# Second-order linear attention over 16 heads: from all pairs of token tiles to a running state

## The edit

Only the own tile of each query tile still goes by scores. All earlier tiles are kept as a state of features by values, which each tile but the last of a step adds to. The 17 values [1, x/2] are multiplied with one another cyclically, 9 partners each, which is 153 features: 126 in a main part for each head and 27 (padded to 32) in a rest part, which 4 heads share. VectorE makes the features of the queries, GpSimd those of the keys, both with tokens in partitions. TensorE turns the query features (4 + 1 transposes a tile), ScalarE brings them out of PSUM with weights 1 and 2. TensorE adds the update to a PSUM bank, and ScalarE copies all of it (128 x 390) to SBUF for the next tile. The front stage projects q, k and the values with tokens in partitions for the first batch only; the second batch's 24 projections stand in the middle of the attention stage, after tile 31 of 64. The loops over the steps are unrolled; Wo is loaded once; the prefix sums and the copy of the values on GpSimd are gone.

TensorE, for each of 64 tiles n:

```diff
-                    for k, (j, i) in enumerate(UNITS):
-                        if i == 0:
-                            pe.wait_ge(y_out, tiles + j + 1)
...
-                        if k + NS < NU:
-                            scores(step, units, side, k + NS)
...
-                        for h in range(HG):
-                            for r in range(0, P, HALF):
-                                last = pe.matmul(y_bank[j % 2][r:r + HALF, h * NV:(h + 1) * NV], a[:, h, r:r + HALF],
-                                                 v_now[:, side, i, h, :],
-                                                 start=(j == 0 and h == 0), stop=(i == j), skip_group_check=True)
-                        last.then_inc(weighed, 1)
+                for n in range(ALL):
+                    s_, j, hg = place(n)
+                    update(n)
+                    own_tile(n)
+                    earlier_tiles(n)
+                    turn_features(n + 1)
+                    turn_y(n - 1)
+                    if n + 2 < ALL:
+                        scores(n + 2)
+                    if j in (5, 6):
+                        output(2 * s_, j - 5)
+                    if j in (1, 2):
+                        output(2 * s_ - 1, j - 1)
+                    if n == ALL // B - 1:
...
+                        for v in range(UNITS_B):
+                            if v >= 4:
+                                tokens_taken(pe, 1, v - 4)
+                            project_tokens(pe, 1, v, token_bank[v % 4])
```

Its new parts:

```diff
+                def own_tile(n):
+                    pe.wait_ge(masked, n + 1)
+                    at_least(pe, y_out, n)
+                    for h in range(HG):
+                        for r in range(0, P, HALF):
+                            last = pe.matmul(y_of(h)[r:r + HALF], sq_diag[:, n % 2, h, r:r + HALF],
+                                             values[:, j, hg * HG + h, :],
...
+                def earlier_tiles(n):
+                    pe.wait_ge(f_main_out, i)
+                    pe.wait_ge(state_out, keys_with(n - 1))
+                    for h in range(HG):
+                        for r in range(0, P, HALF):
+                            pe.matmul(y_of(h)[r:r + HALF], f_main[:, side, h, r:r + HALF], st[:, h, :],
+                                      start=False, stop=False, skip_group_check=True)
+                    pe.wait_ge(f_rest_out, i)
+                    for r in range(0, P, HALF):
+                        for p in range(PAIR):
+                            rows = slice(p * HALF, (p + 1) * HALF)
+                            last = pe.matmul(bank[r:r + HALF, 2 + p, 0:PAIR * NV], f_rest[rows, side, r:r + HALF],
+                                             st[rows, HG:HG + PAIR, :].rearrange("p h e -> p (h e)"),
+                                             start=False, stop=True, skip_group_check=True)
...
+                def update(n):
+                    pe.wait_ge(fk_in, made + 1)
+                    at_least(pe, state_out, made)
+                    for h in range(HG):
+                        for r in range(0, P, HALF):
+                            pe.matmul(state_bank[r:r + HALF, h * NV:(h + 1) * NV],
+                                      feat_k[:, made % 2, h, r:r + HALF], values[:, j, hg * HG + h, :],
...
+                    for h in range(HG):
+                        at = (HG + h % PAIR) * NV
+                        last = pe.matmul(state_bank[REST * h:REST * (h + 1), at:at + NV],
+                                         rest_k[:, made % 2, h, :], values[:, j, hg * HG + h, :],
```

ScalarE and VectorE, for each tile:

```diff
+                for n in range(ALL):
+                    take_state(n)
+                    take_main(n + 1)
+                    take_rest(n + 1)
+                    copy_y(n - 1)
+                    square(n + 2)
...
+                for n in range(ALL):
+                    s_, j, hg = place(n)
+                    mask_own(n + 1)
+                    last = n == ALL // B - 1
+                    if not last:
+                        query_features(n + 2)
+                    if j == 7:
+                        add_heads(2 * s_)
+                    if j == 3 and s_:
+                        add_heads(2 * s_ - 1)
+                    normalise_tile(n)
```

The features, on VectorE for queries and on GpSimd for keys:

```diff
+        def features(eng, main, rest_, x, done):
+            lead = [list(d) for d in x.ap][:-1]
+            for out, (lo, hi) in zip((main, rest_), PARTS_OF):
+                own = x[:, :, lo:hi].unsqueeze(3).to_broadcast([P, HG, hi - lo, REACH])
+                reach = bass.AP(tensor=x.tensor, offset=x.offset + lo, ap=[*lead, [1, hi - lo], [1, REACH]])
+                out = out[:, :, 0:(hi - lo) * REACH].rearrange("p h (i d) -> p h i d", d=REACH)
+                last = eng.tensor_tensor(out, own, reach, ALU.mult)
+            last.then_inc(done, 1)
```

More of the change, by code:

```diff
@@ L53, in shape_constants @@
     mean = np.full((P, P), 1.0 / D, np.float32)
-    ones = np.ones((P, P), np.float32)
     m, n = np.arange(P)[:, None], np.arange(P)[None, :]
     causal = (m <= n).astype(np.float32)
-    square = np.stack([ident, ident - mean, mean, ones, causal], axis=1)
+    weight = np.full((P, P), 2.0, np.float32)
+    weight[9::9, 0] = 1.0
+    for h in range(HG):
+        weight[32 * h:32 * h + 27:9, 1] = 1.0
+    square = np.stack([ident, ident - mean, mean, weight, causal], axis=1)
     q, k = np.arange(WIN)[:, None], np.arange(WIN)[None, :]
@@ L107, in build @@
         identB = sb("identB", [P, P], BF16)
-        ident, centre, mean, ones, causal = (square[:, k, :] for k in range(5))
+        ident, centre, mean, weight, causal = (square[:, k, :] for k in range(5))
         cols = sb("cols", [P, COLS])
@@ L420, in _ @@
                     start["set_constants"](pool)
[L421 to L425, removed]
+                    pool.memset(values[:, :, :, AV:NV], 1.0).then_inc(ones_in, 1)
+                    for at in (0, XF):
+                        pool.memset(x_ext[:, :, :, :, at:at + 1], 1.0).then_inc(ones_in, 1)
+                    for t in range(NT):
+                        wrap(pool, 0, t)
                 @block.tensor
@@ L478, in _ @@
                         at_least(dve, p3_done, u - 1)
-                        dve.tensor_tensor(rest[:, u % 2, :], ps[u % 4][:, :], part[:, u % 4, 0, (u // 4) % 2, :],
+                        dve.tensor_tensor(rest[:, u % 2, :], ps[u % 4], part[:, u % 4, 0, (u // 4) % 2, :],
                                           ALU.subtract).then_inc(r1_done, 1)
@@ L483, in _ @@
                         if u % 2:
-                            take_values(dve, u, ps[4 + u % 4][:, :], v_by_dve)
+                            take_tokens(dve, 0, u, ps[4 + u % 4])
                     third(NQK - 1)
[L486 to L492, removed]
+                    for v in range(NQK + 1, UNITS_B, 2):
+                        take_tokens(dve, 0, v, ps[4 + v % 4])
+        wo = s("a_wo", [P, AH * AV // P, D])
+        feat_q = s("feat_q", [P, 2, HG, P])
+        feat_k = s("feat_k", [P, 2, HG, P])
+        rest_q = s("rest_q", [P, 2, HG, REST])
+        rest_k = s("rest_k", [P, 2, HG, REST])
+        f_main = s("f_main", [P, 2, HG, P])
+        f_rest = s("f_rest", [P, 2, P])
+        state = s("state", [P, 2, HG + PAIR, NV])
+        sq = s("sq", [P, 2, HG, P])
         sq_diag = s("sq_diag", [P, 2, HG, P])
@@ L513, in _ @@
+                gather(sp, 1)
                 start["load_tables"](sp)
-                with sp.Fori(1, NIT) as it:
-                    sp.wait_ge(heads_out, it * 2 + 2)
+                for it in range(2, NIT):
+                    sp.wait_ge(scored, (it - 1) * NT)
                     gather(sp, it)
-                    load_wo(it)
             @block.gpsimd
             def _(pool):
[L521 to L545, removed]
-                        prefix_sums(step, side)
+                def key_features(n):
+                    s_, j, hg = place(n)
+                    if j == NT - 1:
+                        return
+                    b = s_ // NHG
+                    pool.wait_ge(x_wrapped, b * NT + j + 1)
+                    made = keys_with(n) - 1
+                    at_least(pool, updated, made - 1)
+                    x = x_ext[:, j, 1, hg * HG:(hg + 1) * HG, :]
+                    features(pool, feat_k[:, made % 2], rest_k[:, made % 2], x, fk_in)
@@ L547, in _ @@
+                for feat in (feat_q, feat_k):
+                    pool.memset(feat[:, :, :, XM * REACH:P], 0.0).then_inc(pads_in, 1)
+                for feat in (rest_q, rest_k):
+                    pool.memset(feat[:, :, :, (XF - XM) * REACH:REST], 0.0).then_inc(pads_in, 1)
+                for n in range(ALL):
+                    if n == ALL // B:
+                        for t in range(NT):
+                            wrap(pool, 1, t)
+                    key_features(n)
                 start["scale_tables"](pool)
@@ L550, in _, with scores @@
             def _(pe):
-                pe.sem_inc(heads_out, 4)
-                pe.sem_inc(weighed, NA)
```

(209 more changed lines are left out.)

254 lines of the change are left out of this document (88 added, 166 removed).

## What the kernel has to compute

```python
def taylor_exp(x):                       # 16 values to 1 + 16 + 256 features
    x2 = (x[..., :, None] * x[..., None, :]).reshape(*x.shape[:-1], d * d) / r2
    return jnp.concatenate([ones, x / rrd, x2 / rd], axis=-1)     # d = 16, rrd = 2, rd = 4, r2 = sqrt(2)
q, k = (h @ Wq), (h @ Wk)                # (b, 16 heads, l, 16)
v = (h @ Wv)                             # (b, 16 heads, l, 64)
qf, kf = taylor_exp(q), taylor_exp(k)
A = jnp.tril(jnp.einsum('bhnf,bhmf->bhnm', qf, kf))
y = jnp.einsum('bhnm,bhme->bhne', A, v)
z = 1.0 / (jnp.einsum('bhlf,bhlf->bhl', qf, jnp.cumsum(kf, axis=2)) + EPS)
out = (y * z[..., None]).transpose(0, 2, 1, 3).reshape(b, l, 16 * 64) @ Wo
```

## Baseline

| what | before |
|---|---|
| median of 3 runs, us | 1402.52 (1400.33 to 1402.80) |
| the profiled execution's own time, us | 1404.09 |
| its span in the profile, us | 1402.2 |
| TensorE matmul busy over the span | 1150.9 us (82%) |
| ScalarE, VectorE, GpSimd busy over the span | 855.2, 846.7, 510.4 us |
| in 83 to 412 us: TensorE, ScalarE, VectorE, GpSimd busy | 296.5, 187.7, 99.2, 58.0 us of 329.0 |
| in 83 to 412 us: granted TensorE clock, DMA share | 0.99, 0.20 |
| first product with the values in the attention stage starts at | 80.82 us |

### One profiled run, no edit

One profiled execution on the slowest core, in us unless ns is written; L12 is line 12 of the kernel. 1 busy time (PEld: TensorE's weight loads), 2 busy tenths in 40 slices (PEclk: granted clock), 3 DMA queues, 4 the chain that ended last, 5 costly groups with the idle time before them and its releaser, 6 DMA issues. The chain is left out here.

```text
span 1402.2 us, 43578 instructions
## 1 busy us (share of the span) xinstructions
PE 1150.9 (82%) x15200; PEld 795.0 (57%) x15200; DVE 846.7 (60%) x1610; ACT 855.2 (61%) x2278; POOL 510.4 (36%) x291
## 2 busy tenths in 40 slices
PE   6779899899986898999989878215798989898985
PEld 3357677677762566666666653101366666666664
DVE  3523223333324877777777745994787777777763
ACT  5435566555553676767767666623467767676774
POOL 0011111111132654554555521841464555545440
PEclk9989999999997999999999998657899999999997
DMA  2851112221001101010110100000110010201001
GB/s 70 214 170 46 32 30 52 52 52 44 14 2 38 32 17 32 15 30 22 30 30 15 30 1 16 0 0 23 31 28 20 16 30 15 53 15 30 15 16 30
DMA packets 32411, 49.37 MB, mean 35 GB/s; under 512 B 4309, under 2 KB 20521, under 8 KB 32041
## 3 DMA queue, kind: packets, MB, share of 16 engines
q1 hardware_dynamic: 32296, 47.70, 13.5%
HBM read 23.57 MB, written 7.34 MB: 22 GB/s over the span
## 5 line engine op out<-in xcount | busy, mean ns | idle before, releaser
L1071 ACT ACTIVATE prob<-bank,neg_max 128x128 f32<-128x128 f32 x512 | 180.2, 385 | 67.5 <-DVE neg_max L1206 67.4
L888 PE MATMUL bank<-wqkv,h 128*128 (+1 forms) x384 | 199.4, 646 | 25.2 <-DVE h L1143 16.2
L1308 POOL TENSOR_TENSOR prob<-prob,p_inv 128x1024 f32<-128x1024 f32 x64 | 121.3, 1896 | 250.9 <-DVE p_inv L1213 250.9
L1295 POOL TENSOR_TENSOR rot_b<-rot_a,rot_b 128x1024 f32<-128x1024 f32 x64 | 151.0, 2360 | 142.1 <-DVE rot_b L1188 142.1
L661 ACT ACTIVATE sq<-bank,eps_col 128x512 f32<-128x512 f32 x288 | 174.7, 699 | 12.4 <-PE bank L566 11.6
L619 PE MATMUL bank<-v_now,sq 128*64 128x65 f32 x3584 | 144.0, 221 | 4.6 <-issue 4.6
L688 DVE SCALAR_TENSOR_TENSOR sq_diag<-sq,square 128x512 f32<-128x512 f32 x64 | 45.3, 709 | 149.6 <-ACT sq L661 149.6
L1301 POOL TENSOR_TENSOR rot_a<-rot_b,qk_scale 128x1024 f32<-128x1024 f32 x64 | 121.7, 1902 | 29.7 <-ACT qk_scale L1061 29.6
L566 PE MATMUL bank<-q_stack,k_stack 96*64 96x128 bf16 x2304 | 116.5, 222 | 19.2 <-ACT sq L661 12.6
L619 PEld LDWEIGHTS bank<-v_now,sq 128*64 128x64 f32 x3584 | 124.6, 138 | 4.8 <-issue 4.8
L532 POOL TENSOR_TENSOR v_prefix<-v_prefix,v_now 128x260 f32<-128x260 f32 x40 | 29.5, 738 | 252.5 <-PE bank L604 252.4
(11 more groups left out here) (135 smaller groups left out, 2638.2 us busy)
## 6 DMA issues: line engine op xcount, KB each, us to landing
v_mix<-v_nat SPq DMA_DIRECT2D x64, 256.0 KB, 3.7
parts_dram<-part SPq DMA_DIRECT2D x16, 384.0 KB, 6.4
q_stack<-parts_dram SPq DMA_DIRECT2D x48, 128.0 KB, 3.8
k_stack<-parts_dram SPq DMA_DIRECT2D x48, 128.0 KB, 4.0
rot<-in_rot SPq DMA_DIRECT2D x2, 1024.0 KB, 6.4
wqkv<-in_wqkv SPq DMA_DIRECT2D x1, 1536.0 KB, 15.9
w<-in_w SPq DMA_DIRECT2D x4, 341.0 KB, 3.6
x_tok<-in_x SPq DMA_DIRECT2D x4, 256.0 KB, 3.9
```

Of the source, the lines that this page charges most:

```text
L888: last = pe.matmul(bank[:, :], h[:, par, b, :], wqkv_flat[:, bass.ds(layer1 + k * INNER, INNER)], start=True, stop=True)
L1071: last = act.activation(prob[:, b, hd, :], sim_bank[half][:, hh * P:(hh + 1) * P], ACT.Exp, bias=neg_max[:, b, half, hh:hh + 1], accum_out ...
L1295: pool.tensor_tensor(rot_b[:, b, :], rot_a[:, b, :], rot_b[:, b, :], ALU.add)\
L1308: pool.tensor_tensor(prob[:, b], prob[:, b], p_inv[:, b, :].unsqueeze(2).to_broadcast([P, HEADS, P]), ALU.mult)\
```

## Forecast, written ahead of the run

TensorE was taken to bound the attention stage: 260 us of tiles, 21 of projections and 4 of filling and draining make 285, saving 62; with better fill nearing 85, 72 was taken, giving 1330 us, between 1295 and 1365.

## Timing with the edit

Run time went down by 3.0%.

| what | before | after |
|---|---|---|
| median, us | 1401.42 (4 runs) | 1358.51 (1355.78 to 1362.14, 4 runs) |
| ratio to the kernel before | | 0.9699, 95% interval 0.9666 to 0.9732 |
| span of the profiled execution, us | 1402.2 | 1360.1 |
| attention stage, first matmul (before) or VectorE's first memset (after) to the end of the last addition, us | 347.5 (72.8 to 420.3) | 281.1 (72.4 to 353.5) |
| from there to the first addition of the recurrent layer, us (layer 1) | 430.8 (420.3 to 851.1) | 456.1 (353.5 to 809.6) |

The kernel is faster by 43 us (1401.42 - 1358.51). In the two profiled executions the attention stage gave 66.4 us, and the attention and feed-forward layer behind it, whose code the diff doesn't touch, took 25.3 us of that back.

A forecast was written before the change was run, and what follows sets the result against it.

The forecast's parts named there:

- TensorE bounds the stage: Attention stage: TensorE bounds it, with about 35 us of work in a step of 42.5 us before the change.
- The time of the stage: Attention stage after the change: 260 us for the tiles, 21 for projections, 4 for filling and draining, 285 together.
- A full tile: TensorE in the new attention stage: 3.6 us for each full tile, seven transposes estimated at 1.1 of it.
- 22 us of projections (21 forecast): Attention stage: the second batch's 24 projections add 21 us.
- the old 82%: Attention stage: TensorE's filled share of a step before, kept for the new tiles, turning 213 us into 260.
- the better fill: Attention stage: if the loop through the other engines hides well, the fill improves and the saving nears 85 us.
- The round through ScalarE and VectorE: Attention stage: longest loop, from turned features to the next own products, about 6.6 us for two tiles, under TensorE's sum.
- The strongest way to the other side: Attention stage: tiles pass all engines in turn at 5.5 us, 377 us with projections, kernel 1432; slower given 0.04.
- The front stage stayed as it was: Stage before attention: it ends on its DMAs and stays as it is.
- the later layers aren't touched: Layers behind the attention stage: not touched by the change; no cost given for them.
- a gain of 72 us: Whole kernel: saving taken between 62 us at the old fill and nearly 85 us at a better one.

## Looking back

### Why the prediction was right on the side and the range, and too high on the gain

The main cause of the measured outcome: the attention stage does less work on TensorE (busy 263.6 us, before 312.3), which sets its pace before and after, and so went from 347.5 to 281.1 us; and the unrolled stage moved VectorE's later code to a place where the loop of the next layer is read from memory again in each pass, which cost 25.3 us there (430.8 to 456.1). With 60 instructions that do nothing put into VectorE's idle time at the start, and nothing else changed, the kernel took 1335.7 us in place of 1358.5, and that layer 429.5.

- That TensorE bounds the stage was right. With 224 transposes added, the stage grew by 26.1 us, 0.117 us for each, so nothing hides TensorE's work; after the change it is busy 94% of the stage and stands for 17.7 us.
- The time of the stage was right, 285 us forecast and 281.1 measured, but two of its terms were off against one another, and that is luck. A full tile was priced at 3.6 us and takes 3.9: update, state products and their rest parts cost 1.8 us in place of 1.4, the transposes 0.8 in place of 1.1. By the distances between the starts of the groups, times their counts, the 64 tiles are about 229 us of TensorE work in place of 213, and with 22 us of projections (21 forecast) that fills 89% of the stage (an estimate from the trace), where the sum kept the old 82%. So the better fill, for which the prediction allowed a saving of up to 85 us, did come, and the dearer tiles used up most of it: the stage saved 66.4.
- The round through ScalarE and VectorE was rightly put under TensorE's sum. Without the key features on GpSimd, VectorE's mask fell from 1.01 to 0.71 us and the stage stayed, 280.7 against 279.6 us. The strongest way to the other side, that each tile goes through all engines one after the other at 5.5 us and the kernel gets slower, did not appear. The front stage stayed as it was, as forecast: the attention stage begins at 72.4 us, before at 72.8.
- Wrong was the step "the later layers aren't touched". No line of them is, but the place of their code is. I read that from the diff and not from the program. VectorE's part of the stage was a loop of 82 instructions and became straight code, which moved the next loop of 284 instructions from 102 to 35, counted modulo 128. In five passes VectorE waited 14.7 us at the head of the loop with 26 packets of code in the trace (none before), and TensorE, after standing 3.2 us in each pass, worked at the lower clock for a while, which made it busy 11.2 us longer.
- Forecast was a gain of 72 us, measured were 43. 66 in the stage less 25 behind it gives 41 in the profiled executions. The measured 1358.5 us lie inside the range of 1295 to 1365, but only 6.5 us from its end, and nothing in the range was meant for code read again: it held by its width. Without that side effect the kernel took 1335.7 us, close to the 1330 forecast.

What was shown, and what is argued. Shown: the place of VectorE's code alone makes and takes away the effect. With 48 added instructions it left the next layer (429.1 us) and came up in the last layer (574.7 us from 544.3 for the rest of the kernel); with 60 it is in neither; and the kernel before, with 74 added, has it too (1409.9 us against 1400.5). Argued: that the loop then touches four blocks of 128 instructions and that this is one too many for what VectorE keeps. Loops that start at 35, 48 and 60 had it, and those at 11, 12, 26, 33, 72, 80, 82, 95 and 102 had not, which fits a stretch of 28 places, but the size of a block and its shift against the count are fitted, and no run measured the store itself. Open is what sets the size of one wait (1.9 us at 48, 2.9 at 35, 4.1 at 60).

### What to carry to other kernels

A change that unrolls, lengthens or shortens an engine's code moves all loops behind it, so compare the same stretch of untouched layers before and after, pass by pass, with equal instruction counts as the sign that the work is the same. Waits on "issue" at the first instruction of a loop body, together with packets on an instruction queue in every pass, were here the mark of code that is read again, and a few idle instructions ahead of it are a cheap test; then look at every later loop too, since the first cure here only moved the fault. When one engine is over 90% busy in a stage, a sum of its work forecasts that stage, but price each new kind of matmul and the share of filled time apart: here the total came within 4 us because one was too low by about 16 us and the other by seven points.

### What the runs showed of the hardware that was not expected

- A loop of 284 VectorE instructions ran with at most two code packets in five passes in some places and with 25 or 26 in others. In the kernel before, shifted by idle instructions, a start at 33 (modulo 128) had none and one at 48 had 25; in the changed kernel one at 35 had 26. The waits were 9.4 to 20.7 us in five passes.
- A wait of 3 us on VectorE cost more than itself: TensorE's clock fell behind it to the lower level in each of the five passes, so that the loss in five passes was 25.3 us for 14.7 us of waiting. With waits of 1.9 us the clock fell in two passes, and the loss was 12.3 us for 9.4. A longer wait did not cost more clock: with waits of 4.1 us the mean clock over the five passes was 0.97, with waits of 2.9 us 0.95.
- The mask on VectorE took 1010 ns on average beside GpSimd's products and 713 ns without them, with no effect on the stage; the division beside it took 424 ns in both.
